# A transformer block's attention steps: GpSimd makes keys and normalised input first, and DMA swaps the key copies

**Profiler page.** One profiled execution on the slowest core, in us unless ns is written; L12 is line 12 of the kernel. 1 busy time (PEld: TensorE's weight loads), 2 busy tenths in 40 slices (PEclk: granted clock), 3 DMA queues, 4 the chain that ended last, 5 costly groups with the idle time before them and its releaser, 6 DMA issues.

```text
span 1065.0 us, 18441 instructions
## 1 busy us (share of the span) xinstructions
PE 876.6 (82%) x5872; PEld 673.5 (63%) x5872; DVE 570.8 (54%) x1226; ACT 529.0 (50%) x992; POOL 590.2 (55%) x717
## 2 busy tenths in 40 slices
PE   6877777887777887777888989998888888888998
PEld 6655555665545665555666666666666666657997
DVE  3663544544444543454555555555555455556885
ACT  3654334544334544334555555555455444545775
POOL 4555656555665555665555555544455555555784
PEclk9988889988889988888999999988899888989999
DMA  9100000000000000000000000000000000000001
GB/s 242 45 1 1 1 1 0 0 0 0 0 0 0 0 0 0 0 0 1 8 8 8 9 8 7 7 0 7 7 7 7 7 7 7 2 1 1 21 25 36
DMA packets 20642, 12.90 MB, mean 12 GB/s; under 512 B 10752, under 2 KB 18944, under 8 KB 20608
## 3 DMA queue, kind: packets, MB, share of 16 engines
q1 hardware_dynamic: 20608, 12.46, 4.5%
HBM read 10.36 MB, written 2.10 MB: 12 GB/s over the span
## 4 chain that ended last, share of the span: by engine, by line
issue 44%; POOL 30%; PE 20%; DVE 2%; POOLq 2%; ACT 1%; DMA 1%; SPq 0%; DVEq 0%
POOL fold L413 11%; PE ps_m L966 3%; PE ring L907 3%; PE ring L1037 2%; PE ps_s L1025 2%; PE ring L1025 2%; POOL kd0l L376 2%; POOL xg L346 2%; POOL kd0h L373 2%; POOL xn L350 2%; PE ps_s L921 2%; POOL P L393 2%; POOL kd1l L376 2%; POOL kd1h L373 2%; POOL xz L400 2%
## 5 line engine op out<-in xcount | busy, mean ns | idle before, releaser
L393 POOL TENSOR_TENSOR P<-P,rs 128x1024 f32<-128x1024 f32 x64 | 121.8, 1903 | 380.6 <-DVE rs L705 380.6
L717 DVE TENSOR_TENSOR Ul<-ring,Uh 128x512 fp32r<-128x512 f32 (+1 forms) x256 | 161.5, 682 | 233.0 <-ACT Uh L545 233.0
L530 ACT ACTIVATE P<-P 128x512 f32<-128x512 f32 x128 | 80.7, 631 | 208.5 <-DVE P L697 208.5
L521 ACT ACTIVATE T<-ring 128x512 f32<-128x512 f32 x256 | 153.2, 601 | 26.8 <-PE ring L907 4.6
L545 ACT ACTIVATE Uh<-ring 128x512 fp32r<-128x512 f32 (+1 forms) x256 | 135.2, 596 | 49.6 <-PE ring L954 49.3
L879 PE MATMUL ps_s<-ident,xn 128*128 128x128 f32 x64 | 18.5, 384 | 161.6 <-POOL xn L350 145.3
L921 PE MATMUL ps_s<-T,xf 128*64 128x512 f32 x512 | 130.8, 611 | 1.0 <-DVE P L697 1.0
L879 PEld LDWEIGHTS ps_s<-ident,xn 128*128 128x128 f32 x64 | 8.1, 178 | 188.9 <-issue 169.0
L693 DVE TENSOR_REDUCE mx<-ps_s 128x8 f32<-128x512 f32 x128 | 86.5, 676 | 45.6 <-PE ps_s L921 45.6
L679 DVE COPY xf<-ps_s 128x256 f32<-128x256 f32 x30 | 12.7, 424 | 154.7 <-ACT cth L509 53.4
L697 DVE TENSOR_TENSOR P<-ps_s,mx 128x512 f32<-128x512 f32 x128 | 88.5, 692 | 6.5
(11 more groups left out here) (182 smaller groups left out, 2384.8 us busy)
## 6 DMA issues: line engine op xcount, KB each, us to landing
cx<-in_ctx SPq DMA_DIRECT2D x32, 96.0 KB, 2.6
out<-xs SPq DMA_DIRECT2D x16, 128.0 KB, 1.8
wst0k<-in_L_xattn_Wk SPq DMA_DIRECT2D x1, 512.0 KB, 4.0
wst0q<-in_L_xattn_Wq SPq DMA_DIRECT2D x1, 512.0 KB, 4.8
wst0v<-in_L_xattn_Wv SPq DMA_DIRECT2D x1, 512.0 KB, 7.3
P<-in_L_xattn_Wo SPq DMA_DIRECT2D x1, 512.0 KB, 8.6
wst1q<-in_L_xattn_Wq SPq DMA_DIRECT2D x1, 512.0 KB, 8.2
wo_st<-in_L_xattn_Wo SPq DMA_DIRECT2D x1, 512.0 KB, 10.3
```

Source lines behind the costliest of these rows:

```text
L393: pool.tensor_tensor(v, v, rs[:, p, :].unsqueeze(2).broadcast_to([128, H, N]), ALU.mult).then_inc(p_norm, 1)
L521: act.activation(T[:, :, 2 * i:2 * i + 2, :].rearrange("d b h s -> d h b s"), ring[bank][:, :].rearrange("d (h b s) -> d h b s", h=2, b=GB ...
L530: act.activation(v, v, ACT.Exp, scale=SCALE).then_inc(exp_done, 1)
L717: dve.tensor_tensor(u_dst(1, p, c, a), u_src(p, c, a), u_dst(0, p, c, a).bitcast(f32), ALU.subtract).then_inc(u_lo, 1)
```

**Starting point.**

| | before |
|---|---|
| time, median of 3 runs (lowest to highest) | 1067.81 us (1060.92 to 1070.08) |
| the profiled execution's own time, and its span | 1066.92 us, 1065.0 us |
| busy: PE, DVE, ACT, POOL | 876.6, 570.8, 529.0, 590.2 us |
| granted TensorE clock, mean over the span | 0.902 |
| TensorE idle before the turn (L879), and of it until POOL's xn | 161.6 us, 145.3 us |
| one step of the first attention (POOL L393 at 266.76 and at 299.14 us) | 32.38 us |
| one step of the second attention (POOL L393 at 603.65 and at 630.77 us) | 27.12 us |
| PE busy and granted clock, 250 to 312 us | 47.60 us, 0.86 |
| PE busy and granted clock, 560 to 690 us | 117.40 us, 0.93 |
| load of a context tile (96 KB), from issue to landing | 2.6 us |

**Reference program.**

```python
def _attn(xq, xc, Wq, Wk, Wv, Wo, bo):
    B, N, _ = xq.shape
    S = xc.shape[1]
    q = (xq @ Wq).reshape(B, N, HEADS, D_HEAD)
    k = (xc @ Wk).reshape(B, S, HEADS, D_HEAD)
    v = (xc @ Wv).reshape(B, S, HEADS, D_HEAD)
    scores = jnp.einsum('bnhd,bshd->bhns', q, k) * D_HEAD ** (-0.5)
    attn = jax.nn.softmax(scores, axis=-1)
    out = jnp.einsum('bhns,bshd->bnhd', attn, v).reshape(B, N, HEADS * D_HEAD)
    return out @ Wo + bo
...
x = _attn(_ln(x, g1, b1), _ln(x, g1, b1), Wq1, Wk1, Wv1, Wo1, bo1) + x
x = _attn(_ln(x, g2, b2), context, Wq2, Wk2, Wv2, Wo2, bo2) + x
x = _geglu_ff(_ln(x, g3, b3), Wp, bp, Wf, bf) + x
```

**Change tried.** At the head of a step POOL now makes the key copies of group J + 1, then xz, xg and xn of group J + 2, and only then the normalisation of P of pair 1 and the first fold of the sums. The tile kn is gone: one operation over all 128 partitions writes the high keys into kd, a second the low keys. This leaves each batch item's keys on one half of the partitions; four DMAs on SyncE's queue copy the high and the low part across to the other half, into blocks 2 and 3 of kd. `u_products` of the first attention waits for these DMAs and picks its block with `key_block`. The three parts of `OUT_SPLIT` are as they were.

```diff
--- before.py
+++ after.py
@@ -73,7 +73,6 @@
         xf = [sb(f"xf{k}", [128, GT]) for k in range(2)]
 
         kd = [[sb(f"kd{k}{s}", [128, GB, 128], f32r) for s in "hl"] for k in range(2)]
-        kn = sb("kn", [128, PP, D])
         cx = [sb(f"cx{k}", [128, GB, DC]) for k in range(2)]
         ct = [sb(f"ct{s}", [128, GT], f32r) for s in "hl"]
 
@@ -154,9 +153,9 @@
         ln_z = sem("ln_z")
         xg_done = sem("xg_done")
         xn_ready = sem("xn_ready")
-        kn_hi = sem("kn_hi")
         kd_hi = sem("kd_hi")
         kd_ready = sem("kd_ready")
+        kd_swap = [sem(f"kd_swap{k}") for k in range(2)]
         xt_fill = sem("xt_fill")
         xt_hi = sem("xt_hi")
         xt_lo = sem("xt_lo")
@@ -253,6 +252,10 @@
             t = 128 * p + 64 * (c // 2)
             return U[s][0:DK[a], c % 2:H:2, t:t + N]
 
+        def key_block(p, b, e, a):
+
+            return 2 * p + b if a == 1 else (p if b == e else PP + p)
+
         block = stack.enter_context(nc.Block())
 
 
@@ -300,7 +303,7 @@
             def load_context(k, buf, first):
                 if not first:
 
-                    sp.wait_ge(kd_ready, 8 * (k + A2 - 1))
+                    sp.wait_ge(kd_ready, k + A2 - 1)
                     sp.wait_ge(xt_fill, k + A2 - 1)
                 src = ctx_in[bass.ds(GB * k, GB), :, :].rearrange("b s d -> s b d")
                 for r in (0, 64):
@@ -308,6 +311,18 @@
 
             load_context(0, 0, True)
             load_context(1, 1, True)
+
+            def swap_keys(K, buf):
+
+                sp.wait_ge(kd_ready, K + 1)
+                for s in range(2):
+                    for r in (0, 64):
+                        sp.dma_start(kd[buf][s][r:r + 64, PP:2 * PP, :].bitcast(f32),
+                                     kd[buf][s][64 - r:128 - r, 0:PP, :].bitcast(f32)).then_inc(kd_swap[buf], 16)
+
+            with sp.Fori(0, NG // 2) as i:
+                for c in range(2):
+                    swap_keys(2 * i + c, c)
             with sp.Fori(1, NG // 2) as i:
                 for c in range(2):
                     load_context(2 * i + c, c, False)
@@ -348,43 +363,26 @@
                 if not first:
                     pool.wait_ge(xt_fill, K)
                 pool.tensor_tensor(xn[:, :, :], xg[:, :, :], bb, ALU.add).then_inc(xn_ready, 1)
-                if ln == 0:
-                    key_hi(K, ln)
-
-            def key_hi(K, ln):
-
-                pool.tensor_tensor(kn[:, :, :].bitcast(f32r), xg[:, :, :],
-                                   bet[:, ln:ln + 1, :].broadcast_to([128, PP, D]), ALU.add).then_inc(kn_hi, 1)
 
             def key_copies(K, buf, a, first=False):
 
                 if not first and known(K) > 1:
                     pool.wait_ge(u_fill, 8 * K - 8)
                 if a == 0:
-                    pool.wait_ge(kn_hi, K + 1)
+                    pool.tensor_tensor(kd[buf][0][:, 0:PP, :], xg[:, :, :],
+                                       bet[:, 0:1, :].broadcast_to([128, PP, D]), ALU.add).then_inc(kd_hi, 1)
+                    pool.wait_ge(kd_hi, K + 1)
                     pool.wait_ge(xn_ready, K + 1)
-                    hi, lo = [t[:, :, :].rearrange("r (p b) d -> r p b d", b=2) for t in kd[buf]]
-                    n = 0
-                    for b in range(2):
-                        rows = slice(64 * b, 64 * b + 64)
-                        off = bet[rows, 0:1, :].broadcast_to([64, PP, D])
-                        for r in (0, 64):
-
-                            pool.tensor_tensor(hi[r:r + 64, :, b, :], xg[rows, :, :], off, ALU.add)\
-                                .then_inc(kd_ready, 1)
-                            pool.wait_ge(kd_ready, 8 * K + (n + 1))
-                            pool.tensor_tensor(lo[r:r + 64, :, b, :], xn[rows, :, :], kn[rows, :, :],
-                                               ALU.subtract).then_inc(kd_ready, 1)
-                            pool.wait_ge(kd_ready, 8 * K + (n + 2))
-                            n += 2
+                    pool.tensor_tensor(kd[buf][1][:, 0:PP, :], xn[:, :, :],
+                                       kd[buf][0][:, 0:PP, :].bitcast(f32), ALU.subtract).then_inc(kd_ready, 1)
                 else:
                     k = K - A2
                     pool.wait_ge(cx_in[buf], 16 * (k - buf) + 32)
                     pool.tensor_tensor(kd[buf][0][:, :, 0:DC], cx[buf][:, :, :],
                                        one[:, :].unsqueeze(2).broadcast_to([128, GB, DC]), ALU.mult).then_inc(kd_hi, 1)
-                    pool.wait_ge(kd_hi, k + 1)
+                    pool.wait_ge(kd_hi, K + 1)
                     pool.tensor_tensor(kd[buf][1][:, :, 0:DC], cx[buf][:, :, :],
-                                       kd[buf][0][:, :, 0:DC].bitcast(f32), ALU.subtract).then_inc(kd_ready, 8)
+                                       kd[buf][0][:, :, 0:DC].bitcast(f32), ALU.subtract).then_inc(kd_ready, 1)
 
             def normalise(K, p, buf=0):
 
@@ -418,17 +416,17 @@
 
             def step(J, par, a):
 
-                if known(J) > 0:
-                    normalise(J, 1, par)
                 if known(J) < 31:
                     key_copies(J + 1, 1 - par, phase(J + 1, a))
-                    fold_sums(J + 1, 0)
                 pool.wait_ge(ln_rstd, J + 3)
                 centre_scale(J + 2, phase(J + 2, a))
                 gain_offset(J + 2, phase(J + 2, a))
+                if known(J) > 0:
+                    normalise(J, 1, par)
                 if known(J) == 31:
                     ff_weights()
                 if known(J) < 31:
+                    fold_sums(J + 1, 0)
                     normalise(J + 1, 0)
                 inverse_std(J + 3)
                 if known(J) < 31:
@@ -940,7 +938,9 @@
 
             def u_products(K, p, par, a, with_t=True, banks=range(4)):
                 pe.wait_ge(pt_lo, 4 * K + (2 * p + 2))
-                pe.wait_ge(kd_ready, 8 * K + 8)
+                pe.wait_ge(kd_ready, K + 1)
+                if a == 0:
+                    pe.wait_ge(kd_swap[par], 32 * (K - par) + 64)
                 for c in banks:
                     b, e = c // 2, c % 2
                     r = 64 * e
@@ -951,7 +951,7 @@
                             pe.wait_ge(u_lo, 8 * K + 4)
                     o = u_src(p, c, a).rearrange("d h n -> d (h n)")
                     for n, (s, m) in enumerate(PARTS):
-                        last = pe.matmul(o, kd[par][s][r:r + 64, 2 * p + b, 0:DK[a]],
+                        last = pe.matmul(o, kd[par][s][r:r + 64, key_block(p, b, e, a), 0:DK[a]],
                                          pt[r:r + 64, :, m, 64 * b:64 * b + 64], start=(n == 0), stop=(n == 2))
                     last.then_inc(u_fill, 1)
```

**Predicted.** TensorE's wait for xn at the turn was taken as the bound: 115 + 45 us of wait plus 15 us of slow matmuls, 175 us, less about a sixth, gives 145 us gained; 920 us forecast, range 885 to 970 us.

**Outcome.** New time over old: 0.8093, so faster.

| | before | after |
|---|---|---|
| median | 1066.37 us (4 runs, 1060.92 to 1070.08) | 862.38 us (4 runs, 859.91 to 866.18) |
| ratio to before, 95% interval | | 0.8093 [0.8046, 0.8141] |
| span of the profiled execution | 1065.0 us | 860.9 us |
| PE busy / PE idle (span less busy) | 876.6 / 188.4 us | 826.7 / 34.2 us |
| granted TensorE clock, mean | 0.902 | 0.993 |

The kernel became 204 us faster, more than the range of 885 to 970 us allowed. The span fell by 1065.0 - 860.9 = 204.1 us. Two differences add up to it: TensorE is idle for 188.4 - 34.2 = 154.2 us less, and it is busy for 876.6 - 826.7 = 49.9 us less with the same 5872 matmuls.

The account below looks back on a forecast made before the run.

Parts of the forecast that it names:

- The wait as the bound, and that all of it would go: At the turn, TensorE's wait for POOL's xn would vanish: 115 us over the first attention, 45 us over the second.
- The swap DMA off the path: Swapped keys are wanted only after the third part of the heads, so a DMA of some 3 us delays nothing.
- P of pair 1 is wanted only later: In POOL's step, P of pair 1 can move behind xn, being wanted only after the third part of the heads.
- Without it I expect another 1 us a step in the first attention, 15 us: Matmuls after the turn's wait take 0.41 us instead of 0.28; without the wait, 15 us more is saved.
- I take about a sixth off: Cut from 175 to 145 us, as TensorE meets next waits sooner: exponentials, evictions of U, or its clock.

**Why the prediction was too slow.**

The main cause of the outcome: TensorE was the engine that the attention steps waited on, and it stood still in every step until GpSimd (POOL) had written the normalised input xn, which GpSimd did only after it had normalised P of pair 1, made eight key copies and folded a sum. The kernel before waited there for 145 us of the span, by the page of its profile. The change makes xn 4.8 us before TensorE asks for it, the wait is gone, and with it the low clock that the waits had left behind. TensorE's idle time fell by 154.2 us and its busy time by 49.9 us; together they are the 204.1 us of the span. The kernel went from 1066.37 to 862.38 us.

- **The wait as the bound, and that all of it would go: right.** The prediction put xn at 1.8 us or more ahead of TensorE, and the wait at 115 + 45 = 160 us. TensorE's idle time fell by 154.2 us, and no wait for xn is left in the trace. The lead was larger than forecast, since GpSimd starts its keys at TensorE's last U product and not at the former start of P.
- **The swap DMA off the path: right.** A copy lands 2.0 us after issue (median), TensorE shows no wait for one, and the kernel with the keys by DMA alone, in the old order, gained 78.5 us and did not lose.
- **P of pair 1 is wanted only later: right** for the change as made. It shows how little room there was, though: with the new order alone, the fold came late enough for VectorE to hold the evictions of U by 2.0 us, and TensorE waited about 1.4 us a step for them.
- **"Without it I expect another 1 us a step in the first attention, 15 us": the term that was mis-sized.** It stood for the low clock after the wait, was taken from a few matmuls there (0.41 us in place of 0.28), and was given to the first attention alone. The clock's share was about 50 us: the same matmuls kept TensorE busy for 49.9 us less, and with the standstill filled by matmuls of no use, with the wait left as it was, the kernel took 1019.22 us in place of 1068.49. By that run about 19 us of it lie in the first attention, near the forecast, and 31 us in the second, where the prediction had put none. The row for the second attention's wait was read and the clock behind that wait was not.
- **"I take about a sixth off", 30 us, for new waits: this failed.** Between 100 and 400 us, in the first attention, the only wait of TensorE in the trace is one for VectorE, 2.9 us in total; after the change it is busy for 96% of the span. The clock, named as one of the reasons for the deduction, moved the other way: 0.902 to 0.993.

The forecast was a gain of 145 us. Leaving out the deduction gives 30 us more, the clock 50 us in place of 15, and the idle time 154 us in place of 160: that is 204 us, which was measured. The deduction and the clock are thus the two terms that put the time below the forecast, and most of the clock's miss is the 31 us of the second attention.

The mean clock stood on the page of the profile before the forecast: 0.902, and 0.86 from 250 to 312 us. The Trainium skill, in the page "TensorE: Matmul & The Clock Gate", section "HAM oscillation — how this bites in real kernels", describes a kernel whose TensorE waits in every tile and starts each next tile at half clock, so that a transition is paid per tile. In the first attention of this kernel windows of 2 us show just that, once a step: in the step shown by the windows of the kernel before, the clock is 0.50 when the work begins at 280.87 us. In the second attention the matmuls behind a wait of 3.0 us began at 1.00, and the clock fell some 1.5 us later. The same page's section "Terms" puts the penalty at the time throttled times (1 - K/N). By the mean clock, TensorE's throttled time here is 2 x (1 - 0.902) x 1065 = 209 us, and the penalty by that rule would be an estimated 104 us. The measurements disagree: 49.9 us of busy time and 49.3 us by the filled standstill. One part of the difference is idle time: in 278 to 280 us the clock is 0.50 and TensorE's busy time 0.00, and of 210 us at low clock in the trace TensorE was busy in 146. The other part is in the work itself: the change took the busy time at low clock from 146 to 10 us, 136 us less, and that saved 49.9 us, a little over a third and not half. The output products between 281.8 and 284.3 us did start only every 0.21 us, against 0.12 us in the kernel after. Why the whole lost less than that was not tried.

**What to carry to other kernels.**

Where an engine that works in order waits once in every step for another, look at what the other does ahead of the tile that is waited for, and put the producers first whose consumer is nearest; that order alone gave 183 of 204 us here. When a wait of TensorE is costed, add the work that runs at the lower clock after it: read the granted clock in windows of 2 us from the start of the wait to well behind its end, in every stage that has the wait, and count the busy time at low clock; of 136 us of it the change won back 50 us here. Making a producer cheaper (one operation over all partitions and a DMA for the other half, in place of eight operations) pays by what it brings forward, 79 us in the old order and about 20 us in the new one.

**What the runs showed of the hardware.**

- A GpSimd add over 64 partitions x 256 elements took 0.72 us in the kernel before, and one over 128 x 256 took 0.72 us there and 0.73 us in the kernel after: halving the partitions gave nothing, so eight half-width operations cost four times two full-width ones.
- The granted clock need not fall inside the wait. In the second attention of the kernel before, after a wait of 3.0 us that ended at 613.1 us, it was 1.00 to the end of the wait and 0.50 from 614.6 to 618.0 us. In the kernel with the keys by DMA alone, in the old order, the mean clock was 0.97 over waits of 2.7 us a step (100 to 400 us) and 0.90 over waits of 3.0 us (560 to 750 us). After six of twelve waits of 2.6 to 2.7 us the clock fell, and those steps were about 1.4 us longer than the others. Why some waits were followed by a fall and others not was not tried.
- More work made the kernel faster: 1160 matmuls added to a TensorE that would have stood still took 49 us off.
